# Zero products on TensorE ahead of score banks only, no longer ahead of maximum banks

**Profiler page.** How to read it: one execution, slowest core, us unless ns; L and a number is a source line. 1 busy time by engine, 2 the same in 40 slices (tenths; PEclk the granted TensorE clock), 3 DMA queues, 4 the chain that set the end, 5 groups by cost and what they waited for, 6 DMA issues and landing times.

```text
span 2948.0 us, 36755 instructions
## 1 busy us (share of the span) xinstructions
PE 2272.2 (77%) x11735; PEld 1203.6 (41%) x11735; DVE 1923.8 (65%) x3186; ACT 1729.2 (59%) x4070; POOL 1594.0 (54%) x1630
## 2 busy tenths in 40 slices
PE   0025858898888988788787888898888888888886
PEld 0012424444444544344343444444444454445442
DVE  6988668766876587675766668785764455544451
ACT  0004437665676566565665757676576666766683
POOL 6674477774667457464555536767366645650000
PEclk9999658978797678887788888887798787989796
DMA  4446455564556545454345554556545544453110
GB/s 98 94 103 130 93 124 118 114 138 120 105 112 135 117 90 120 105 127 105 80 112 106 123 122 93 112 115 129 105 95 114 128 97 97 96 104 91 39 32 15
DMA packets 203217, 305.97 MB, mean 104 GB/s; under 512 B 44593, under 2 KB 103410, under 8 KB 203026
## 3 DMA queue, kind: packets, MB, share of 16 engines
q0 software_dynamic: 51200, 104.96, 24.3%
q1 hardware_dynamic: 151826, 198.68, 23.4%
HBM read 239.47 MB, written 62.95 MB: 103 GB/s over the span
## 4 chain that ended last, share of the span: by engine, by line
PE 51%; DVE 22%; ACT 13%; issue 9%; DMA 4%; SPq 1%; ACTq 0%; DVEq 0%
PE PVO L809 10%; PE G L793 8%; PE MX L766 8%; DVE mx L992 7%; ACT MX L613 6%; PE PVO L708 4%; DVE top L938 4%; DVE score L940 3%; DMA q_st<-mrow 3%; PE G L751 3%; ACT probs L603 3%; PE G L832 2%; PE G L838 2%; PE G L819 2%; PE MX L773 2%
## 5 line engine op out<-in xcount | busy, mean ns | idle before, releaser
L500 POOL DMA_INDIRECT fetched<-table,index x1600 | 1583.0, 989 | 1037.4 <-DVE agg L958 489.6
L992 DVE TENSOR_REDUCE mx<-MX 128x1 fp32r<-128x640 f32 (+6 forms) x704 | 719.9, 1026 | 574.0 <-PE MX L773 567.8
L603 ACT ACTIVATE probs<-G 128x512 f32<-128x512 f32 (+1 forms) x1216 | 682.5, 577 | 575.9 <-PE G L796 328.8
L613 ACT ACTIVATE MX<-MX,mx 128x128 f32<-128x128 f32 (+7 forms) x1024 | 732.0, 718 | 173.7 <-DVE mx L992 169.4
L793 PE MATMUL G<-q_st,k_st 97*128 97x512 f32 (+3 forms) x1536 | 649.7, 469 | 105.4 <-DMA q_st<-mrow 43.1
L766 PE MATMUL MX<-k_st,q_st 96*128 96x512 f32 (+3 forms) x1536 | 556.6, 450 | 159.8 <-ACT MX L613 121.9
L708 PE MATMUL PVO<-still 128*128 128x256 bf16 x1391 | 408.8, 294 | 0.0
L766 PEld LDWEIGHTS MX<-k_st,q_st 96*128 96x128 f32 x1536 | 302.1, 232 | 251.3 <-ACT MX L613 164.7
L809 PE MATMUL PVO<-probs,v_sb 128*32 128x512 f32 (+3 forms) x3072 | 402.7, 603 | 0.1
L793 PEld LDWEIGHTS G<-q_st,k_st 97*128 97x128 f32 x1536 | 313.7, 223 | 212.2 <-DMA q_st<-mrow 56.8
L938 DVE MAX8 top<-score 128x8 f32<-128x1024 f32 x256 | 312.6, 1221 | 2.5
(11 more groups left out here) (145 smaller groups left out, 2055.0 us busy)
## 6 DMA issues: line engine op xcount, KB each, us to landing
q_st<-q_cols SPq DMA_DIRECT2D x192, 256.0 KB
adj_t<-in_adj SPq DMA_DIRECT2D x64, 512.0 KB, 4.2
q_cols<-q_hl SPq DMA_DIRECT2D x64, 512.0 KB, 3.6
fetched<-table,index POOLq DMA_INDIRECT x1600
rep<-sx_cols SPq DMA_DIRECT2D x256, 64.0 KB
k_st<-sx_cols SPq DMA_DIRECT2D x192, 64.0 KB
sx_cols<-sx_hl SPq DMA_DIRECT2D x16, 512.0 KB, 4.6
xa<-in_x SPq DMA_DIRECT2D x8, 512.0 KB, 10.7
```

The source lines that it names most:

```text
L500: pool.indirect_dma_start(fetched[k % 2][:, r, :], None, table[k // T][:, :], bass.IndirectOffsetOnAxis(ap=index[:, k % IDX, r:r + 1], axi ...
L603: act.activation(probs[k % NP][:, 0:ne * w], gbank("score", k)[:, 0:ne * w], ACT.Exp)\
L613: last = act.activation(MX[k % 2][:, base:base + n_cols], MX[k % 2][:, base:base + n_cols], ACT.Exp, bias=mx[j % 2][:, e, t:t + 1].bitcast ...
L992: dve.tensor_reduce(mx[j % 2][:, e0:e0 + ne, t], src, AX.X, ALU.max, negate=True).then_inc(mx_dve, 1)
```

**Old kernel.**

| | before |
|---|---|
| median of 3 runs | 2963.05 us (2953.15 to 2970.89) |
| profiled execution: time, span | 2949.78 us, 2948.0 us |
| mean granted TensorE clock | 0.83 |
| busy: TensorE, VectorE, ScalarE, GpSimd | 77%, 65%, 59%, 54% |
| chain that ended last, by engine | PE 51%, DVE 22%, ACT 13%, issue 9%, DMA 4% |
| zero products (line 708) | 1391, 408.8 us busy, mean 294 ns |
| maximum products (line 766) | 1536, 556.6 us busy |
| score products (line 793) | 1536, 649.7 us busy |

**Computes.**

```python
q = jnp.einsum('bnsd,neod->bneso', sx, wq)
k = jnp.einsum('bnsd,nod->bnso', sx, wk)
v = jnp.einsum('bnsd,nod->bnso', sx, wv)
scores = jnp.einsum('bnesd,bntd->bnest', q, k) * d ** 0.5 + causal
att = jax.nn.softmax(scores, axis=-1)
qkv = jnp.einsum('bnest,bntd->bnesd', att, v)
```

**Change tried.** One line is taken out: the call ahead of the wait for a maximum bank. The same call ahead of a score bank stays as it was.

```diff
                     if k == max_from[j]:
                         pe.wait_ge(qk_in[j % 3], 96 * (j // 3 + 1))
-                    stream_zeros()
                     wait(pe, den_act, k - 1)
                     ps = MX[k % 2]
                     for e in range(e0, e0 + ne):
```

**Forecast.** The prediction took TensorE, with 51% of the chain that ended last and a clock moving between full and half, as the bound. Against about 19 us gained stood 45 us lost; net about 20 us more, 2982 us, range 2930 to 3050.

**Outcome.** New time over old: 1.0049, so close to no change.

| | before | after |
|---|---|---|
| median of 20 runs each | 2953.42 us (2935.49 to 2970.89) | 2967.62 us (2946.83 to 2992.21) |
| ratio after to before | | 1.0049, 95% interval 1.0027 to 1.0070 |
| span of the profiled execution | 2948.0 us | 2977.7 us |
| mean granted clock, profiled execution | 0.830 | 0.814 |
| time at the half level | 1002 us | 1108 us |

The time at the half level is twice the missing part of the mean clock times the span, 2 x (1 - 0.814) x 2977.7 us. The kernel became slower by about 14 us, although TensorE has 449 products fewer to do.

A forecast was written before the change was run, and what follows sets the result against it.

The forecast's parts named there:

- The mechanism: On TensorE: removing zero products saves work but lowers the granted clock, so more time runs at half level; net about 20 us more.
- both terms: On the end time: about 19 us gained from removed TensorE work, 45 us lost by a lower clock.
- the three outcomes: Whole kernel: faster by over 0.5% with chance 0.29, within 0.5% with 0.23, slower by over 0.5% with 0.48.
- The count: Zero products ahead of maximum banks: 9 of 27 in 32 us, so a third of all 1391, some 460.
- The saving: TensorE ahead of maximum banks: 0.10 us per zero product, 46 us; about 37 us unhidden, about 19 us on the end.
- two stretches of 8 us: TensorE clock: a stretch with eight zero products ran at 1.00, one without any at 0.50, though full of maximum products.
- The loss of mean clock: TensorE: mean clock 0.83 falls by 0.03 without a third of the zero products, putting 177 us more at half clock.
- The price of the clock: 177 us more at half clock, on work needing half that at full: 88 us, by the chain's share 45 us.
- The strongest other way: Zero products ahead of score banks hold the clock alone; only the 19 us gain stays, ending near 2944 us; no own chance.

**Why the prediction was right, and which of its sizes were off.**

The main cause of the outcome is the granted clock of TensorE. The zero products add nothing to the result, but they hold the clock at its full level more of the time. With all of them taken out the mean clock fell from 0.830 to 0.759 and the kernel took 3075.29 us instead of 2947.76 us. Without those ahead of the maximum banks, the change at hand, the clock fell to 0.816; by the estimate below that cost 27 to 35 us, the removed work gave back 13 to 21 us, and the kernel went from 2953.42 to 2967.62 us.

These two terms are estimates from runs at many clocks, and they take it that two runs of one kernel differ by the clock alone. Among the 20 runs of the changed kernel 0.01 of mean clock goes with 24 us (2946.83 us at 0.824, 2980.74 us at 0.810), among two sets of 17 runs of the kernel before with 22 and 25 us. The lines are apart: at a clock of 0.830 the kernel before takes 2947 us by one set and 2955 us by the other, the changed one would take 2934 us. That difference of 13 to 21 us is what the removal saves by itself. The changed kernel runs at a mean of 0.816. For the 20 runs of the kernel before beside it no clocks are known; at their mean of 2954 us its two lines give 0.827 and 0.831, and the two sets themselves have means of 0.830 and 0.832. A fall of 0.011 to 0.015 at 24 us for each 0.01 is 27 to 35 us.

That the zero products move the clock, and not the other way round, is shown by taking out and putting in work that nobody needs:

| zero products ahead of maximum banks | ahead of score banks | mean clock | ratio to before |
|---|---|---|---|
| none | none | 0.759 | 1.0491 |
| 449 of 256 columns | none | 0.777 | 1.0322 |
| none (the change) | 942 of 256 | 0.816 | 1.0049 |
| 449 of 256 (before) | 942 of 256 | 0.830 | 1 |
| none | 942 of 384 | 0.835 | 1.0017 |
| 449 of 512 | 942 of 256 | 0.838 | 1.0065 |

The clock rises with the amount of zero columns down the whole table, and nearly the same amount at another place (none ahead of maximum banks, 942 of 384 columns: 2945.98 us beside 2947.76 us) gives the time of the kernel before at no lower a clock. The Trainium skill (TensorE: Matmul & The Clock Gate, section "What's actually happening") says that the throttled state is the default and activity releases it. The table agrees that more work on TensorE goes with a higher clock; which level is the default it does not show.

The prediction point by point:

- The forecast was about 20 us slower, 2982 us in a range of 2930 to 3050 us; 14 us slower and 2967.62 us were measured. The mechanism, the direction and the signs of both terms were right. The two terms as stated, 45 us lost and 19 us gained, make 26 us, where the prediction said about 20. The starting point was high as well: the 2963 us of three runs, against 2953.42 us of twenty.
- Of the three outcomes the likeliest was said to be slower by over 0.5%, with a chance of 0.48. Measured was 0.49%, within 0.5%, which had the smallest chance, 0.23; the interval of 0.27 to 0.70% spans the border.
- The count, some 460 zero products as a third of all, was right: 1391 less 942 is 449.
- The saving was put at 19 us: 0.10 us each, less a fifth that hides in waits, times TensorE's 51% of the chain. The estimate at an equal clock, 13 to 21 us, holds that, though not each step: directly behind a score product a zero product costs 0.14 us (from score to score product the median is 0.93 us before and 0.79 us after), behind the value products 0.04 us (1.65 and 1.61 us to the next score product).
- The clock was argued from two stretches of 8 us, one with eight zero products at 1.00 and one with none at 0.50, "full of maximum products". They differ in more than zero products: in the second only three pairs of maximum products start, and ten products of the gate and the feed-forward part stand between them. The experiments, not this contrast, bear the mechanism out.
- The loss of mean clock was a guess of 0.03 with no row behind its size; it was 0.011 to 0.015, since the zero products ahead of score banks hold most of the clock: with those gone instead it fell to 0.777.
- The price of the clock was mis-sized the other way: 45 us for 0.03, 15 us for each 0.01, against 22 to 25 us by the spread of runs. A hundredth of mean clock is about 59 us at the half level, so about 0.40 us of time go with each us at the half level, where the prediction had half of 51%. The chain's share is an average over the whole kernel; that TensorE sets the time more often where the clock is low would explain the difference, and is not shown.
- The two errors on the clock partly cancelled: the whole loss was forecast at 45 us and was 27 to 35 us. That the forecast came so near is in part luck.
- The strongest other way, that the zero products ahead of score banks hold the clock alone and 2944 us remain, did not come; they hold most of it, not all.

The busy share of TensorE says none of this: it is 77% before, after and without any zero products, at spans of 2948.0, 2977.7 and 3055.7 us. The Trainium skill (Perfetto Trace Analysis, section "Identifying the Most-Contended Engine") warns that matmul busy time is a poor measure of how near TensorE is to its limit; the three busy shares agree.

**What to carry to other kernels.**

Useless work on an engine can be worth more than it costs when it holds the clock: judge it by the granted clock of many runs, and by the time at an equal clock, not by its busy time. Price such work by the steps from start to start at each place where it stands, since what hides behind one neighbour is paid in full behind another. The best amount here lay near that of the kernel before: a third fewer zero columns and a third more each lost about half a per cent.

**What the runs showed of the hardware that was not expected.**

- The zero products as a whole are worth 4.3 to 4.9% (by medians and by the ratio): 3075.29 us without them, 2947.76 us with them, at mean clocks of 0.759 and 0.830. Their gain levels off: the 449 ahead of maximum banks are worth 30 us where they stand alone and 14 us beside the others, and doubling their width gave 0.007 of clock where removing them had cost 0.011 to 0.015.
- The clock falls often: counted in windows of 1 us, from the full to the half level 87 times in the profiled execution of the kernel before, 98 times after the change and 105 times without any zero product.
- The clock fell after short waits as well. In the kernel after TensorE waited 1.43 us for a load and 2 us later went on at the half level, where the kernel before, with the same zero products, had no wait and stayed at full; the timeline shows two projection products of 512 columns (line 751) in 1.85 us there, and in 1.12 us at the full level in the kernel before.

```profile
2419.89 0.50 PE L792 MATMUL G<-q_st,k_st 97*128 97x512 f32 x1 [1.43 <-DMA q_st<-mrow]
...
2421.85 1.85 PE L751 MATMUL G<-sx,w_m 32*128 32x512 f32 x2
```

```profile
2394.45 1.12 PE L751 MATMUL G<-sx,w_m 32*128 32x512 f32 x2
```
